# Gated graph steps by batch instead of by feature half, x loaded by batch, part of the last scaling on GpSimd

**Trace summary.** The page is one execution under the profiler, slowest core; times in us unless marked ns, Lnnn a source line. Parts: engine busy times, 40 slices in busy tenths (PEclk is TensorE's granted clock), DMA queues, the critical chain, the costliest instruction groups (busy, mean ns, idle before and its releaser), DMA issues.

```text
span 200.0 us, 3513 instructions; the slowest of 8 cores (195.8 to 200.0 us)
## 1 busy us (share of the span) xinstructions
PE 180.2 (90%) x1254; PEld 150.0 (75%) x1254; DVE 144.7 (72%) x387; ACT 114.2 (57%) x279; POOL 17.1 (9%) x30
## 2 busy tenths in 40 slices
PE   6699999999999999999998999999766999876970
PEld 6598888888888888988875896878555979654740
DVE  1597859594387287898767966858988479899684
ACT  4415925383564356607467885137819649699930
POOL 1000000000000000023000002200013020002032
PEclk9969999999999999999999999999975799999998
DMA  7892001700000000000000000000000000000002
GB/s 138 267 292 92 3 0 6 281 6 0 0 2 0 3 0 0 0 0 3 0 0 2 3 0 3 26 26 0 5 0 2 0 3 0 3 0 28 30 27 78
DMA packets 3904, 6.65 MB, mean 33 GB/s; under 512 B 560, under 2 KB 1712, under 8 KB 3888
## 3 DMA queue, kind: packets, MB, share of 16 engines
q1 hardware_dynamic: 3888, 6.43, 10.8%
HBM read 5.38 MB, written 1.05 MB: 32 GB/s over the span
## 4 chain that ended last, share of the span: by engine, by line
PE 72%; ACT 14%; DVE 6%; DMA 3%; issue 2%; SPq 1%; POOLq 0%; POOL 0%; DVEq 0%; ACTq 0%
PE gate_bank L381 58%; ACT r_tanh L697 5%; PE gate_bank L553 4%; ACT z_tanh L697 4%; DMA stage<-adjT 3%; PE gate_bank L476 3%; PE gate_bank L543 3%; PE gate_bank L578 2%; ACT hT_hi L711 1%; DVE hT_lo L918 1%; PE gate_bank L493 1%; ACT gate_bank L663 1%; ACT spare_b L299 1%; PE gate_bank L592 1%; DVE move L914 1%
## 5 line engine op out<-in xcount | busy, mean ns | idle before, releaser
L381 PE MATMUL gate_bank<-aT_parts,w_hi 128*128 128x512 f32 x144 | 43.4, 401 | 0.0
L381 PEld LDWEIGHTS gate_bank<-aT_parts,w_hi 128*128 128x128 f32 x144 | 25.8, 188 | 6.1 <-issue 0.4
L381 PE MATMUL gate_bank<-aT_parts,w_lo 128*128 128x512 f32 x72 | 22.6, 395 | 0.0
L697 ACT ACTIVATE r_tanh<-r_tanh,stat 128x256 f32<-128x256 f32 x32 | 16.0, 501 | 4.4 <-DVE stat L900 4.2
L381 PEld LDWEIGHTS gate_bank<-aT_parts,w_lo 128*128 128x128 f32 x72 | 13.5, 188 | 3.3
L697 ACT ACTIVATE z_tanh<-z_tanh,stat 128x256 f32<-128x256 f32 x32 | 15.9, 500 | 0.0
L725 DVE TENSOR_TENSOR aT_parts<-gate_bank,aT_parts 128x512 fp32r<-128x512 f32 x12 | 8.0, 686 | 9.5 <-ACT aT_parts L621 9.5
L621 ACT ACTIVATE aT_parts<-gate_bank 128x512 fp32r<-128x512 f32 x12 | 6.7, 596 | 13.9 <-PE gate_bank L381 13.9
L381 PE MATMUL gate_bank<-rhT_parts,u_hi 128*128 128x512 f32 x48 | 14.6, 402 | 0.0
L900 DVE CUSTOM_DVE_ANT_0 r_tanh<-gate_bank,mask 128x256 f32<-128x256 f32 x32 | 12.1, 420 | 3.3 <-PE gate_bank L543 3.3
L651 ACT ACTIVATE r_tanh<-gate_bank,bias_r 128x512 f32<-128x512 f32 x12 | 8.0, 684 | 10.4 <-PE gate_bank L381 10.4
(11 more groups left out here) (151 smaller groups left out, 453.7 us busy)
## 6 DMA issues: line engine op xcount, KB each, us to landing
x<-x SPq DMA_DIRECT2D x4, 256.0 KB, 6.5
out<-x SPq DMA_DIRECT2D x8, 128.0 KB, 1.7
spare_a<-w4T SPq DMA_DIRECT2D x1, 512.0 KB, 7.5
spare_b<-w3T SPq DMA_DIRECT2D x1, 512.0 KB, 8.8
spare_a<-w5T SPq DMA_DIRECT2D x1, 512.0 KB, 10.0
hT<-xT SPq DMA_DIRECT2D x2, 256.0 KB, 10.1
spare_b<-u3T SPq DMA_DIRECT2D x1, 256.0 KB, 6.4
stage<-adjT SPq DMA_DIRECT2D x1, 256.0 KB, 6.8
```

Of the source, the lines that this page charges most:

```text
L381: last = nc.tensor.matmul(psum, left_at(left[l], c), right_at(right[r], c), start=(start and n == 0), stop=(stop and n == wanted[-1]), ski ...
L697: nc.scalar.activation(L.probs(h)[:, n, :], L.probs(h)[:, n, :], ACT.Exp, scale=-1.0, bias=L.stat[slot % 2][:, n, 0, h:h + 1], accum_out=L ...
```

**Starting point.**

| | before |
|---|---|
| time, median of 3 | 200.55 us (200.31 to 200.76) |
| profiled execution, its own time | 201.79 us |
| its span on the slowest core (core 5) | 200.0 us |
| spans of the 8 cores | 195.8 to 200.0 us |
| PE busy | 180.2 us (90%), 1254 matmuls |
| PEld busy | 150.0 us (75%) |
| DVE busy | 144.7 us (72%) |
| ACT busy | 114.2 us (57%) |
| POOL busy | 17.1 us (9%) |
| chain that ended last, by engine | PE 72%, ACT 14%, DVE 6%, DMA 3% |

**Reference program.**

```python
h = x
for _ in range(3):
    a_in = einsum('nm,bmd->bnd', adj, h); a_out = einsum('nm,bmd->bnd', adj, h)
    av = concatenate([a_in, a_out], -1)
    z = sigmoid(av @ w3.T + w3_b + h @ u3.T + u3_b)
    r = sigmoid(av @ w4.T + w4_b + h @ u3.T + u3_b)
    hv = tanh(av @ w5.T + w5_b + (r * h) @ u5.T + u5_b)
    h = (1 - z) * h + z * hv
x = layernorm(x + h)
q, k, v = (x @ W + b, in 8 heads of 32, for W in Wq, Wk, Wv)
attn = softmax(q @ k.T / sqrt(32) + (1 - adj) * -1e9)
out = layernorm(x + (attn @ v) @ Wo + bo)
```

**Modification.** In the gated steps a PSUM bank now holds both feature halves of one batch, in place of one feature half of both batches. A gate's product is made of matmuls with 256 moving columns, two for each one of before, and the waits of an instruction are for its own batch alone, where they were for both feature halves. The tanh, whose bias differs by feature half, is two ScalarE instructions of 256 columns in place of one of 512; the other element-wise instructions keep their size. x is loaded and turned by batch, and lane 0's second batch is loaded behind u3 and adjT. The turned x1, q, k and v of a batch of attention get buffers that alternate by slot. The scaling at the end of the second layer norm (norm2) runs on GpSimd for batches 0, 1 and 2, and on VectorE for batch 3. All order lists are new.

```diff
@@ -23,7 +23,8 @@
 
 
 RING = 4
-ON_VECTOR = (1, 3, 5)
+COPIER = "AVAVAVAA"
+NORMALISED_ON_GPSIMD = (0, 1, 2)
 
 
@@ -42,80 +43,80 @@
...
-    xt:0 xt:1 warm:5 u:000 a:001 a:000 ul:000 al:000 al:001 u:001 ul:001 r:000 r:001 rl:000 rl:001 a:100 z:000
-    z:001 v:000 w:000 v:001 w:001 al:100 wl:000 wl:001 a:101 al:101 u:100 ul:100 t:000 r:100 t:001 v:100
...
-    t:021 u:111 ul:111 r:111 u:110 ul:110 r:110 rl:110 rl:111 x1:00 z:110 z:111 k:00 q:00 vv:00 v:111
-    score:00 v:110 w:110 turn:00 turn:01 wl:110 turn:02 w:111 wl:111 turn:03 tri:00 mix:00 t:110 t:111
-    score:01 u:121 ul:121 u:120 ul:120 a:120 turn:04 turn:05 a:121 al:120 al:121 turn:06 tri:01 turn:07
-    r:120 rl:120 mix:01 r:121 x1:10 o:00 o:01 ol:00 ol:01 v:120 q:10 k:10 v:121 z:120 vv:10 rl:121
-    score:10 z:121 w:120 w:121 wl:120 wl:121 turn:10 turn:11 turn:12 t:120 t:121 turn:13 tri:10 mix:10
-    score:11 x1:20 turn:14 q:20 k:20 turn:15 turn:16 turn:17 vv:20 tri:11 mix:11 score:20 x1:30 o:10
...
+    xt:0 warm:4 u:000 xt:1 ul:000 a:000 al:000 a:001 al:001 r:000 rl:000 u:001 ul:001 r:001 z:000 v:000 rl:001
+    v:001 w:000 wl:000 w:001 wl:001 z:001 t:000 u:010 ul:010 u:100 a:010 al:010 t:001 u:011 r:010 ul:011
...
+    rl:021 v:021 t:020 z:021 w:021 wl:021 u:101 ul:101 a:100 x1:00 al:100 t:021 a:101 k:00 q:00 vv:00
+    r:100 rl:100 score:00 al:101 z:100 r:101 rl:101 turn:00 v:100 v:101 turn:01 w:100 wl:100 z:101
+    tri:00 turn:02 turn:03 w:101 u:110 wl:101 t:100 mix:00 ul:110 score:01 t:101 a:110 al:110 u:111
+    r:110 turn:04 turn:05 ul:111 turn:06 v:110 tri:01 turn:07 rl:110 a:111 mix:01 z:110 o:00 x1:10 w:110
+    wl:110 o:01 ol:00 k:10 q:10 t:110 vv:10 al:111 ol:01 u:120 score:10 r:111 rl:111 a:120 al:120 z:111
+    ul:120 r:120 rl:120 turn:10 turn:11 turn:12 z:120 turn:13 tri:10 v:111 w:111 wl:111 mix:10 v:120
+    t:111 w:120 wl:120 u:121 ul:121 a:121 al:121 t:120 score:11 r:121 rl:121 v:121 z:121 w:121 wl:121
+    x1:20 turn:14 turn:15 t:121 turn:16 turn:17 k:20 o:10 tri:11 q:20 mix:11 vv:20 x1:30 o:11 ol:10
...
 POOL_ORDER = in_order("""
-    npow:020 npow:021 x1_bo:00 fan:00 fan:01 x1_bo:10 npow2:00 npow2:01 fan:10 npow:120 x1_bo:20
-    npow:121 fan:11 x1_bo:30 fan:20 fan:30 npow2:10 npow2:11 fan:21 fan:31 npow2:20 npow2:21 npow2:30
-    npow2:31
+    npow:020 x1_bo:00 npow:021 fan:00 fan:01 x1_bo:10 npow2:00 norm2:00 npow2:01 fan:10 norm2:01
+    npow:120 x1_bo:20 fan:11 npow:121 x1_bo:30 fan:20 fan:30 npow2:10 npow2:11 norm2:10 norm2:11 fan:21
+    fan:31 npow2:20 npow2:21 norm2:20 norm2:21 npow2:30 npow2:31
 """)
 DMA_ORDER = in_order("""
-    load:x0 load:u3 load:adjT load:w4 load:w3 load:bias load:w5 load:u5 load:x1 load:xT1 load:hold
-    load:wk load:wq load:adj load:wv load:wo load:rows store:00 store:01 store:10 store:11 store:20
-    store:21 store:30 store:31
+    load:x0.0 load:u3 load:adjT load:x0.1 load:w4 load:w3 load:bias load:w5 load:u5 load:x1 load:xT1
+    load:hold load:wk load:wq load:adj load:wv load:wo load:rows store:00 store:01 store:10 store:11
+    store:20 store:21 store:30 store:31
 """)
 
 
...
-                self.x1T, self.qT = (half(self.h_hi, 0), half(self.h_lo, 0)), (half(self.h_hi, 1), half(self.h_lo, 1))
-                self.kT = half(self.hT_hi, 0), half(self.hT_lo, 0)
-                self.oT_parts = half(self.hT_hi, 1), half(self.hT_lo, 1)
-                self.v_sb, self.spread_sb, self.oT = half(self.kept, 0), half(self.move, 0), half(self.move, 1)
-                self.fanned = half(self.kept, 1)
-                self.ring = [four(t)[:, n] for t in (self.r_tanh, self.z_tanh) for n in range(2)]
-                self.probsT = [half(t, n) for t in (self.hT, self.rhT, *self.spare) for n in range(2)]
+                self.x1T, self.kT, self.qT = (
+                    [tuple(of_batch(t, b) for t in pair) for b in range(PAIR)]
+                    for pair in ((self.h_hi, self.h_lo), (self.hT_hi, self.hT_lo), (self.rhT_hi, self.rhT_lo)))
+                self.v_sb = [of_batch(self.kept, b) for b in range(PAIR)]
+                self.oT_parts = of_batch(self.aT_hi, 0), of_batch(self.aT_lo, 0)
+                self.spread_sb, self.oT = of_batch(self.move, 0), of_batch(self.move, 1)
+                self.fanned = half(stage[2], p)
+                self.ring = [of_batch(t, b) for t in (self.r_tanh, self.z_tanh) for b in range(PAIR)]
+                self.probsT = [of_batch(t, b) for t in (self.hT, self.rhT, *self.spare) for b in range(PAIR)]
                 self.stat = [sb(f"stat{p}{n}", [P, C, 2, HEADS]) for n in range(2)]
 
                 slots = LANE_OF_BATCH.count(p)
                 self.stats2, self.mv2 = sb(f"stats2_{p}", [P, slots, C, 6]), sb(f"mv2_{p}", [P, slots, C, 2])
                 self.var2, self.rstd2 = sb(f"var2_{p}", [P, slots, C]), sb(f"rstd2_{p}", [P, slots, C])
                 self.score_bank = self.gate_bank
-                self.v_bank = self.gate_bank[2]
+                G = self.gate_bank
+                self.x1_bank, self.q_bank, self.v_bank = (G[0],) * 3, (G[1],) * 3, (G[2],) * 3
                 self.mix_bank, self.spread_bank = self.gate_bank[0:2]
                 self.out_bank = self.gate_bank[2:4]
 
...
+                what, part = (what[:-2], int(what[-1])) if "." in what else (what, None)
                 if what[:-1] in ("x", "xT"):
                     p = int(what[-1])
                     L = lanes[p]
                     to, source, signal = (L.hT, xT, L.xT_loaded) if what[:-1] == "xT" else (L.x, x, L.x_loaded)
-                    for c in range(C):
-                        sp.dma_start(to[:, c, :], source[p, c]).then_inc(signal[c], 16)
+                    for b in (range(PAIR) if part is None else (part,)):
+                        sp.dma_start(of_batch(to, b), source[p, b]).then_inc(signal[b], 16)
...
-            def gated(name, p, s, c):
+            def gated(name, p, s, b):
                 L = lanes[p]
-                one, both = C * s + c + 1, C * s + C
-                into, beside = L.gate_bank[c], L.gate_bank[2 + c]
+                one = PAIR * s + b + 1
+                into, beside = L.gate_bank[b], L.gate_bank[2 + b]
                 hT, aT, rhT = (L.hT_hi, L.hT_lo), (L.aT_hi, L.aT_lo), (L.rhT_hi, L.rhT_lo)
+
+                def ours(t, c):
+                    return t[:, c, b * N:(b + 1) * N]
+
+                def both(psum, weights, right, start=False, part="all"):
+
+                    for c in range(C):
+                        last = product(psum[:, c * N:(c + 1) * N], weights, right, columns(c), ours,
+                                       start=start and c == 0, stop=False, part=part)
+                    return last
+
...
+                        both(into, weight("u3", s), hT, start=True, part="hi")
                 if name == "ul":
-                    pe.wait_ge(L.hT_lo_made, both)
-                    product(into[:], w_s["u3"], hT, columns(c), whole, start=False, stop=False, part="lo")
+                    pe.wait_ge(L.hT_lo_made, one)
+                    both(into, w_s["u3"], hT, part="lo")
                 if name == "a":
 
-                    pe.wait_ge(L.h_hi_made, both)
+                    pe.wait_ge(L.h_hi_made, one)
 
                     if s > 0:
                         pe.wait_ge(L.h_lo_made, one)
                     elif p == 1:
-                        pe.wait_ge(xT_copied, c + 1)
+                        pe.wait_ge(xT_copied, b + 1)
                     adj_s = weight("adjT", s)
-                    for b in range(PAIR):
-                        product(beside[:, b * N:(b + 1) * N], (L.h_hi, L.h_lo), adj_s,
-                                columns(b * C + c), whole, start=(b == 0), stop=False, late=0, part="hi")
+                    for c in range(C):
+                        product(beside[:, c * N:(c + 1) * N], (L.h_hi, L.h_lo), adj_s,
+                                columns(b * C + c), whole, start=(c == 0), stop=False, late=0, part="hi")
                 if name == "al":
-                    pe.wait_ge(L.h_lo_made, both)
-                    for b in range(PAIR):
-                        last = product(beside[:, b * N:(b + 1) * N], (L.h_hi, L.h_lo), w_s["adjT"],
+                    pe.wait_ge(L.h_lo_made, one)
+                    for c in range(C):
+                        last = product(beside[:, c * N:(c + 1) * N], (L.h_hi, L.h_lo), w_s["adjT"],
                                        columns(b * C + c), whole, start=False, late=0, part="lo")
                     last.then_inc(L.a_prod, 1)
                 if name == "r":
-                    pe.wait_ge(L.a_hi_made, both)
-                    product(into[:], weight("w4", s), aT, columns(c), whole,
-                            start=False, stop=False, part="hi")
+                    pe.wait_ge(L.a_hi_made, one)
+                    both(into, weight("w4", s), aT, part="hi")
                 if name == "rl":
-                    pe.wait_ge(L.a_lo_made, both)
-                    product(into[:], w_s["w4"], aT, columns(c), whole,
```

(109 more changed lines are left out.)

214 lines of the change are left out of this document (111 added, 103 removed).

**Predicted.** TensorE was taken to bound about 10 to 140 us, then an attention chain. Head -0.8, idle time -3.3, clock -1.6, tanh +0.3 and norm2 -0.1 summed to -5.5 us: predicted 195.0 us, range 190.5 to 199.5 us.

**Effect.** Change in run time: -3.1%.

The changed kernel takes 194.27 us (median of 4 runs, 193.62 to 197.47); the kernel before took 200.43 us beside it (199.27 to 200.76). The ratio is 0.9692, 95% interval 0.9638 to 0.9746: faster by 3.1%, inside the predicted range and 0.7 us under the predicted 195.0 us. The execution of 197.47 us ran in a slower state of the chip, at a lower granted clock, and is left out of the ratio. The profiled execution took 194.20 us, with a span of 192.4 us on its slowest core. Mind when comparing profiles that the profiled execution of before (201.79 us) was 1.4 us above the median of its kernel, so its slowest core overstates the gain: spans of 200.0 and 192.4 us. The median cores, 196.8 and 190.4 us, are 6.4 us apart, close to the 6.2 us between the times.

The account below looks back on a forecast made before the run.

Parts of the forecast that it names:

- What bounds the kernel: TensorE bounds from about 10 to 140 us, nearly without a gap; behind that, attention work on ScalarE, VectorE and TensorE.
- Idle time: From 140 us, around batch 1's attention: gated steps strung between its scores take away 3.3 of 4.6 us idle.
- The clock: Behind 140 us, at a granted clock of 0.50: about half of a 3.2 us loss comes back, 1.6 us.
- Halving the width costs TensorE nothing.: Gate matmuls: 256 columns go at the same rate per column as 512, so the gates' TensorE time stays.
- The head: Kernel start, where TensorE waits for loads: 256 KB less ahead of u3 and adjT gains 0.8 us.
- The tanh in two: Gated steps: 36 tanhs, each 0.26 us longer, add 9.3 us on ScalarE, 0.3 us of it on the path.
- norm2 on GpSimd: Second layer norm's scaling: moving it frees a busy VectorE, worth 0.1 us.
- The way to the other side: 12 batch steps: exposed single-lane chain, 4.8 us of gaps plus 3 us of clock, 203.0 us; chance of slower 0.12.

**Why the prediction was right, and what it mis-sized.**

The kernel went from 200.4 to 194.3 us, ratio 0.969 (0.964 to 0.975). The kernels with a part of the change ran beside a kernel before of 201.3 to 201.4 us, and the percentages below are against that one. The main cause is the pair of two things. With gates computed per batch, TensorE waits for one batch's tanh, product, split or transpose and not for those of both; and the order uses that to string single batch steps between the attention items, so that gated work still remains when batch 1's scores leave TensorE waiting. Each alone is worth little. The layout by batch with the orders of before took 202.2 us (+0.3%, interval -0.1 to +0.7%). The layout by feature half with a new order took 200.9 us (-0.55%, interval -1.0 to -0.1%). Both together, without the new head and without GpSimd's part, took 195.2 us (-3.1%). And putting just the waits back on both batches, with an order searched for them, took 200.6 us (-0.5%) with all buffers and banks of the change in place. One reserve stays: the new orders came from moving instructions about in the lists, equally long for each kernel, and a better order for feature halves can't be excluded.

**What bounds the kernel.** The prediction held that TensorE bounds it from 10 to 140 us and a chain of attention work behind that. This was right up to 100 us: the median core is idle 0.0 us from 20 to 100 us before and 0.1 us after. From 100 to 140 us it was already idle 2.7 us before. Behind the transposes of batch 2's attention input x1 nearly as much time passes in both kernels, 50.7 us before and 50.9 after on the slowest cores (medians of the eight 50.4 and 49.4 us).

**Idle time, forecast at -3.3 us from 140 to 156 us.** The way was right and the size near. The median core lost 3.6 us of idle time from 100 to 160 us (6.6 to 3.0); over the whole span it lost 5.4 us (20.0 to 14.6), where the forecast with the head's part was 4.1. But the place was only half right. On the slowest core about 1.7 us of it (2.01 to 0.34) lay between 100 and 140 us, and on the median core 2.4 us (2.7 to 0.3), where the prediction had counted nothing, and the expected stretch kept one wait. VectorE makes the last step's h of lane 1 late, and PE stands 2.62 us:

```profile
145.57 1.08 PE L486 MATMUL gate_bank<-ident,hT 128*128 128x128 f32 x4 [2.62 <-DVE hT L842]
```

**The clock, forecast at -1.6 us.** This term was too small. Worked out as the span times one less the mean granted clock, the median core lost 3.9 us before and 1.7 after, so 2.2 us came back; the slowest core, at 0.963 before and 0.984 after, lost 7.4 and 3.1 us. Before, every core had a stretch at the lower level, 1.2 GHz, of 3 to 10 us between 147 and 158 us, behind the gaps of batch 1's attention; after, three cores of eight have one there, of about 3 us. And the slowest core of the profile before had a second one that the other seven had not, in the head, with a granted clock of 0.83 from 10 to 20 us. The spans of two cores of the profile before, and that stretch on core 5 (busy us of PE, PEld, DVE, ACT and POOL, granted clock, DMA share, GB/s):

```profile
core 5: 200.0 us, clock 0.963
core 6: 195.8 us, clock 0.984
```

```profile
10.00:20.00 10.00, 9.94 (x48) 8.88 (x49) 8.58 (x20) 3.36 (x8) 0.00 (x0) 0.83 0.61 192
```

The prediction took half of the loss of the one stretch that it had read, and on five of the eight cores all of it went. The slowest core kept 2.9 us of half clock behind the 2.62 us wait above. What it gained in clock behind x1 of batch 2 (0.90 to 0.94) went to that wait and to the order, and that part became no shorter there (50.7 and 50.9 us).

**"Halving the width costs TensorE nothing."** This step was wrong, if not by much. It rested on two starts, 0.47 us for two matmuls of 512 columns and 0.23 us for two of 256, which are too coarse to show a cost per instruction. With the same order and nearly the same idle time (1.2 and 1.0 us), the same work took 76.64 us with narrow matmuls and 75.61 with wide ones, 1.0 us more in a stretch with about two thirds of them. Three starts of the kernel after show why such rows can't tell it: they are 0.24 us apart for two matmuls, as the forecast had it to a hundredth.

```profile
14.61 0.40 PE L386 MATMUL gate_bank<-hT_hi,u_hi 128*128 128x256 f32 x2
14.85 0.40 PE L386 MATMUL gate_bank<-hT_hi,u_lo 128*128 128x256 f32 x2
15.09 0.39 PE L386 MATMUL gate_bank<-hT_hi,u_hi 128*128 128x256 f32 x2
```

**The head, forecast at -0.8 us.** The way was right and the size stays open. With the head of before put back, the changed kernel took 195.7 us against 194.5 (ratios 0.9705 and 0.9648, whose intervals overlap) and had 3.1 us of idle time in its first 20 us against 2.1 and 2.7 in two profiles.

**The tanh in two, forecast at +0.3 us.** A tanh of r took 470 ns, as forecast (2 x 470 in place of 684), and its cost on the path is not to be seen: PE is idle 0.1 us in 80 us of gated work on the median core.

```profile
L647 ACT ACTIVATE r_tanh<-gate_bank,bias_r 128x256 f32<-128x256 f32 x24 | 10.0, 470 | 7.1 <-PE gate_bank L386 7.0
```

**norm2 on GpSimd, forecast at -0.1 us.** No gain is to be seen, and it is not quite off the path. One takes 1265 ns, about three times the 0.42 us that VectorE takes. The first of the six, batch 0's, stands on the chain that ended last: behind it GpSimd makes the copy that PE's two transposes at 124.00 us wait for. That costs little, as PE is idle for only 0.25 us there:

```profile
121.84 1.23 POOL x L1014
123.12 0.43 issue
124.00 0.44 PE gate_bank L576 x2
```

The last two are off the path. They end at 187.2 us, ahead of the last reciprocal root of the chain at 188.33 us, which waits for VectorE's variance. The group:

```profile
L1014 POOL TENSOR_SCALAR x<-x,mv,rstd 128x256 f32<-128x256 f32 x6 | 7.6, 1265 | 0.1
```

A kernel with norm2 on VectorE, the old head and a new order had the same gain (195.2 us), so this part isn't needed for it.

**The way to the other side**, a single batch's chain that no longer hides and opens a gap of 0.4 us in each of 12 batch steps, did not come: there are 0.1 us of idle time from 20 to 100 us. The order always has another batch's or lane's matmuls to put between. Its price was given as 203.0 us, where its terms, 195.0 + 4.8 + 3, add up to 202.8.

**The sum.** -5.5 us forecast, -6.2 us measured. That the number came so near is partly luck, because terms missed in opposite ways. On the median core idle time gave 5.4 us in place of 4.1 and the clock 2.2 in place of 1.6, while all the rest became 1.1 us longer (173.2 to 174.3), where the forecast had +0.3 for the tanh, -0.1 for GpSimd and nothing for the narrow matmuls.

**What to carry to other kernels.**

How much must be ready before TensorE may start an item decides what an order can do with it: first ask which waits could be for half as much, then search the order anew, because finer waits with the old order (+0.3%) and a new order with the old waits (-0.5%) each show almost nothing where both give 3.1%. The Trainium skill, "Perfetto Trace Analysis", section "Optimization Strategy", says that interleaving regimes in which the most contended engine differs may help; these runs agree (a ratio of 0.969), but only where the waits were fine enough for it (0.995 with waits for the pair). Before sizing a clock term, read the span and granted clock of every core and look for what the slowest has that the others lack, and price a change of instruction size on a long stretch with the same order on both sides.

**What the runs showed of the hardware.**

- Matmuls of 128x256, each with its own load of 128x128 weights, keep TensorE full: loads are busy in 37.1 us of 40 and PE in 39.7. A load is recorded for 188 ns, yet 379 of them fit into these 40 us, so they overlap one another. In place of 429 matmuls, 661 narrower ones for the same work cost 1.4% in a stretch of 76 us with 1.0 to 1.2 us of idle time.
- A single core of eight had a stretch at the lower clock in the head (0.83 from 10 to 20 us) that the other seven, with the same program, had not, and it was the slowest: in the profiled execution of the kernel before it had a span of 200.0 us at a mean granted clock of 0.963, the others 195.8 to 197.8 us at 0.979 to 0.987. With the order alone changed the slowest core, 199.1 us, was again the only one with such a stretch in the head.
- Two cores of one die were granted 0.81 of the clock from 151 us to the end in one profile, that of the kernel with the order alone changed, while the two others of that die were not.
- With all eight cores' TensorE full from 20 to 100 us the granted clock stayed at 1.00 on each of them, before and after the change.
